# Denominator division and the split of Wo inside the attention, expert weights split without GpSimd, and expert outputs scattered per tile

### Which function is being tuned?

```python
h = _layernorm(x) * (1 + ca) + sa
x = x + ga * attention_0(h)          # 16 heads, causal softmax, then out @ Wo.T + bo
h = _layernorm(x) * (1 + cb) + sb
# experts: logits = h @ w_gate; top 2; softmax of the two logits
#          inter = silu(h @ wi_0[e]) * (h @ wi_1[e]); out = inter @ wo[e]; sum of two, weighted
x = x + gb * experts(h)
h = _layernorm(x) * (1 + ca1) + sa1
x = x + ga1 * attention_1(h)         # softmax(q k) v, then out @ Wo + bo
h = _layernorm(x) * (1 + cb1) + sb1
x = x + gb1 * feed_forward(h)
```

### What does the change do?

`divide` is gone. In the attention, VectorE inverts the denominators as they lie (`share`, all 128 rows and 512 columns, in pieces of 256) and multiplies, ScalarE makes the high part and GpSimd the low part, for a group some items after it was computed; the last groups follow behind the last item. Wo and x are loaded near the end of the attention and Wo is split there; the bias product of the projection is made of split operands and follows the first tile. The low parts of the expert weights are made by VectorE (`low`): groups 0 at the end of the layer norm, 1 at the start of the routing chain, 2 behind the second logit, 3 behind the lists of places; ScalarE makes group 0's high parts ahead of the layer norm's evictions; the loads are split into an early part (in the projection) and a late one (behind its last product). In the tile phase each tile's output is scattered by an indirect transfer to the row of its token and choice, so that the way back is eight plain transfers. Cut to its core:

```diff
             for p in range(2):
+                sp.wait_ge(s_st[p], NI * 16 * DMAS)
+            ld.load(sp)
+            for p in range(2):
                 result(NI - 1, p)
+            sp.wait_ge(s_s2, NI * 2 * N_S2)
+            ld.load_x(sp)
             for p in range(2):
...
+            def low_part(i, c):
+                pool.wait_ge(s_ohi, i * NH + c + 1)
+                part = slice(c * QC, (c + 1) * QC)
+                nc.gpsimd.tensor_tensor(o_lo[:, i, part], q_all[:, i, part], o_hi[:, i, part].bitcast(F32),
+                                        ALU.subtract).then_inc(s_olo, 1)
...
+            def high_part(i, c):
+                act.wait_ge(s_div, (i * NH + c + 1) * CUT)
+                part = slice(c * QC, (c + 1) * QC)
+                nc.scalar.activation(o_hi[:, i, part], q_all[:, i, part], ACT.Copy).then_inc(s_ohi, 1)
+
             def item(i, p, prev, nxt):
                 for s, (c, tb) in enumerate(STEPS):
                     at = max(0, tb * P - c * QC)
+                    if s == 9 and p == 0 and i >= 2:
+                        high_part(i - 2, 1)
+                    if s == 9 and p == 1 and i >= 1:
+                        high_part(i - 1, 0)
                     if s >= PTS or prev is not None:
...
             body(NI - 1, False, True)
             store(NI - 1, 1, 1)
+            ld.high(nc.scalar)
+            high_part(NI - 2, 1)
+            for c in range(NH):
+                high_part(NI - 1, c)
...
+            def share(i, c):
+                for p in range(2):
+                    dve.wait_ge(s_res[p], (i + 1) * 64)
+                for u in range(CUT):
+                    part = slice(c * QC + u * PIECE, c * QC + (u + 1) * PIECE)
+                    nc.vector.reciprocal(k_all[:, i, part], k_all[:, i, part]).then_inc(s_inv, 1)
+                for u in range(CUT):
+                    part = slice(c * QC + u * PIECE, c * QC + (u + 1) * PIECE)
+                    dve.wait_ge(s_inv, (i * NH + c) * CUT + u + 1)
+                    nc.vector.tensor_tensor(q_all[:, i, part], q_all[:, i, part], k_all[:, i, part],
+                                            ALU.mult).then_inc(s_div, 1)
+
...
                     maxima(*it, N_AHEAD, N_S1)
+                    if it[1] == 0 and i >= 2:
+                        share(i - 2, 1)
+                    if it[1] == 1 and i >= 1:
+                        share(i - 1, 0)
...
+            ld.low(nc.vector)
+            share(NI - 2, 1)
+            share(NI - 1, 0)
+            share(NI - 1, 1)
+            dve.wait_ge(s_ohi, NI * NH)
+            part = slice(QC, 2 * QC)
+            nc.vector.tensor_tensor(o_lo[:, NI - 1, part], q_all[:, NI - 1, part], o_hi[:, NI - 1, part].bitcast(F32),
+                                    ALU.subtract).then_inc(s_olo, 1)
 
...
+    def high(self, act):
+        act.wait_ge(self.s_w, 16)
+        act.activation(self.wo_hi[:, :, :], self.wo[:, :, :], ACT.Copy).then_inc(self.s_whi, 1)
+
+    def low(self, dve):
+        dve.wait_ge(self.s_whi, 1)
+        dve.tensor_tensor(self.wo_lo[:, :, :], self.wo[:, :, :], self.wo_hi[:, :, :].bitcast(F32),
+                          ALU.subtract).then_inc(self.s_wlo, 1)
...
+                late_load(sp)
+                sp.wait_ge(s_ps, NT)
+                late.load(sp, late.LATE)
 
...
+                if n == 0:
+                    pe.wait_ge(s_vbb, 2)
+                    for k in range(KC):
+                        for r, (v, w) in enumerate(((vbb_hi, wo_hi), (vbb_hi, wo_lo), (vbb_lo, wo_hi))):
+                            mm = nc.tensor.matmul(psum[4][:, :], v[:, k, :], w[:, k, :],
+                                                  start=(k == 0 and r == 0), stop=(k == KC - 1 and r == 2))
+                    mm.then_inc(s_bp, 1)
...
-    GROUPS = ((4, 5), (6, 7), (0, 1, 2, 3))
+    GROUPS = ((4, 5, 6), (7, 0), (1,), (2, 3))
+    LATE, EARLY = (4, 5, 6, 7), (0, 1, 2, 3)
...
     def high(self, act, group):
         for e in self.GROUPS[group]:
             act.wait_ge(self.s_wi[e], 16)
+            if e in self.EARLY:
+                act.wait_ge(self.s_saved, 16)
             act.activation(self.hi[:, e, :], self.raw[e][:, :], ACT.Copy).then_inc(self.s_whi, 1)
+
+    def low(self, dve, group):
+        for e in self.GROUPS[group]:
+            dve.wait_ge(self.s_whi, self.ORDER.index(e) + 1)
+            dve.tensor_tensor(self.lo[:, e, :], self.raw[e][:, :], self.hi[:, e, :].bitcast(F32),
+                              ALU.subtract).then_inc(self.s_wlo, 1)
...
-            def store(j):
-                sp.wait_ge(s_out, j + 1)
-                sp.dma_start(moe.d_outs[j * P:(j + 1) * P, :], out[j % 2][:, :]).then_inc(s_st[j % 2], 16)
-
...
-                    store(j - 3)
-            for j in range(TILES - 3, TILES):
-                store(j)
+            sp.wait_ge(s_up, TILES)
             for g in range(NT // 4):
                 sp.dma_start(x[:, 4 * g:4 * g + 4, :], d_res[:, 4 * g:4 * g + 4, :]).then_inc(s_back, 16)
+            for i in range(2):
+                sp.wait_ge(s_st[i], 16 * ((TILES - i + 1) // 2))
+            for g in range(NT // 4):
+                for s in range(2):
+                    sp.dma_start(got[s][:, 4 * g:4 * g + 4, :],
+                                 moe.d_outs[s * TOK + g * QC:s * TOK + (g + 1) * QC, :].rearrange("(n p) d -> p n d", p=P)
+                                 ).then_inc(s_got[g], 16)
 
...
+            pair = SEATS[:, 0:TILES]
+            v.tensor_scalar(spare[:, :], pair, 0.5, None, ALU.is_lt)
+            link(v.tensor_scalar(second[:, :], pair, TOK + 0.5, float(TOK), ALU.is_gt, ALU.mult))
+            link(tt(dump[:, :], pair, spare[:, :], ALU.add))
+            v.scalar_tensor_tensor(out=ids[:, :], in0=dump[:, :], scalar=-1.0, in1=second[:, :], op0=ALU.add,
+                                   op1=ALU.subtract).then_inc(s_ids, 1)
             v.tensor_copy(wts[:, :], SEATS[:, TILES:2 * TILES]).then_inc(s_wts, 1)
-
-            last = moe.ORDER[E - 1]
-            dve.wait_ge(moe.s_whi, E)
-            tt(moe.lo[:, last, :], moe.raw[last][:, :], moe.hi[:, last, :].bitcast(F32), ALU.subtract).then_inc(s_dlo, 1)
+            link(tt(spare[:, :], spare[:, :], beyond, ALU.mult))
+            v.scalar_tensor_tensor(out=seats[:, :], in0=dump[:, :], scalar=-1.0, in1=spare[:, :], op0=ALU.add,
+                                   op1=ALU.add).then_inc(s_ids, 1)
+            moe.low(nc.vector, 3)
...
+            pool.wait_ge(s_ids, 2)
+            AHEAD = 7
+            for i in range(TILES + AHEAD):
+                j = i - AHEAD
+                if i < TILES:
+                    if i >= RING:
+                        pool.wait_ge(s_xt, i - RING + 1)
+                    nc.gpsimd.indirect_dma_start(row[i % RING][:, :], None, moe.d_rows[:, :],
+                                                 bass.IndirectOffsetOnAxis(ap=ids[:, i:i + 1], axis=0)
+                                                 ).then_inc(s_in[i % RING], 16)
+                if j >= 0:
+                    pool.wait_ge(s_out, j + 1)
+                    nc.gpsimd.indirect_dma_start(moe.d_outs[:, :],
+                                                 bass.IndirectOffsetOnAxis(ap=seats[:, j:j + 1], axis=0),
+                                                 out[j % 2][:, :], None).then_inc(s_st[j % 2], 16)
 
```

More of the change, by code:

```diff
@@ L651, in ring_order, with attention @@
     return order
-def attention(nc, ctx, t, sem, psum, q_all, k_all, v_all, stack_at, name):
+def attention(nc, ctx, t, sem, psum, q_all, k_all, v_all, stack_at, name, o_lo, o_hi, ld):
     TAIL = 128
@@ L677, in attention @@
          "seen", "split", "ve", "init", "s1", "max", "nm", "mt", "row", "s2", "exp", "sel", "pv", "od", "nch"))
+    s_inv, s_div, s_ohi, s_olo = (sem(f"{name}_{n}") for n in ("inv", "div", "ohi", "olo"))
     NI = B * KC
     DMAS = 12
+    CUT = 2
+    PIECE = QC // CUT
     ORDER = ring_order(2 * NI - 1)
@@ L993, in _ @@
             body(NI - 1, True)
[L997 to L1078, removed]
@@ L1089, in __init__ @@
+class ProjectionLoads:
+    def __init__(self, t, name, layer, d_Wo, d_bo, x, x_src):
+        self.wo = t.at(f"{name}_wo", [P, KC, D], F32, 128)
+        self.wo_lo = t.at(f"{name}_wo_lo", [P, KC, D], FR, 128)
+        self.wo_hi = t.at(f"{name}_wo_hi", [P, KC, D], FR, 136)
+        self.bo = t.at(f"{name}_bo", [P, D], F32, 144)
+        self.s_w, self.s_b, self.s_whi, self.s_wlo, *self.s_x = t.s_proj[layer]
         self.x, self.x_src, self.d_Wo, self.d_bo = x, x_src, d_Wo, d_bo
     def load(self, sp):
-        sp.dma_start(self.wo[:, :, :],
-                     self.d_Wo.rearrange("(k p) n -> p k n", p=P)).then_inc(self.s_w, 16)
@@ new lines, in high, with output_projection @@
+    def high(self, act):
[5 more added lines that the diff above has]
+                          ALU.subtract).then_inc(self.s_wlo, 1)
+def output_projection(nc, ctx, t, sem, psum, o_lo, o_hi, ld, layer, name, prefetch=None, late=None, late_load=None):
```

(59 more changed lines are left out.)

106 lines of the change are left out of this document (40 added, 66 removed).

### What does the profiler show before the change?

How to read it: one execution, slowest core, us unless ns; L and a number is a source line. 1 busy time by engine, 2 the same in 40 slices (tenths; PEclk the granted TensorE clock), 3 DMA queues, 4 the chain that set the end, 5 groups by cost and what they waited for, 6 DMA issues and landing times. The chain is left out here.

```text
span 2301.8 us, 26644 instructions
## 1 busy us (share of the span) xinstructions
PE 1940.0 (84%) x8992; PEld 1352.5 (59%) x8992; DVE 1204.9 (52%) x2676; ACT 790.5 (34%) x1502; POOL 498.4 (22%) x624
## 2 busy tenths in 40 slices
PE   4586999999684599966997999998847999999996
PEld 2464455555473577824874545454625888888885
DVE  3456565656465554545325656564694444444443
ACT  0213555555306155503003555554105111111111
POOL 0000332332334311150002233321510111111111
PEclk7687999999897699987997999999978999999998
DMA  9002334433316266673004343433303000000001
GB/s 312 1 1 56 74 91 93 93 91 74 115 43 254 83 211 205 190 245 128 1 1 92 74 110 74 110 74 96 129 4 125 28 5 24 28 27 27 28 1 73
DMA packets 82863, 200.76 MB, mean 87 GB/s; under 512 B 27248, under 2 KB 27760, under 8 KB 79920
## 3 DMA queue, kind: packets, MB, share of 16 engines
q1 hardware_dynamic: 77056, 180.54, 26.5%
q0 software_dynamic: 5680, 18.62, 2.6%
HBM read 100.80 MB, written 31.20 MB: 57 GB/s over the span
## 5 line engine op out<-in xcount | busy, mean ns | idle before, releaser
L911 ACT ACTIVATE at_pt<-bank 128x512 f32<-128x512 f32 (+3 forms) x768 | 320.3, 495 | 236.8 <-PE bank L842 236.4
L947 DVE CUSTOM_DVE_ANT_0 bank<-bank,neg_row 128x128 f32<-128x128 f32 (+3 forms) x512 | 241.8, 514 | 245.0 <-PE bank L807 245.0
L807 PE MATMUL bank<-at_ks,at_qs 96*128 96x512 f32 (+3 forms) x768 | 263.5, 386 | 47.0 <-DMA at_ks<-at_kh 32.0
L832 PE MATMUL bank<-at_pt,at_ve 128*64 128x512 f32 (+3 forms) x1536 | 289.6, 498 | 0.0
L842 PE MATMUL bank<-at_qs,at_ks 128*128 128x512 f32 (+3 forms) x768 | 265.3, 385 | 28.5 <-ACT at_pt L911 25.9
L842 PEld LDWEIGHTS bank<-at_qs,at_ks 128*128 128x128 f32 x768 | 138.3, 190 | 171.5 <-issue 75.3
L745 POOL TENSOR_SCALAR_AFFINE_SELECT at_pt<-at_pt 128x256 f32<-128x256 f32 x256 | 104.0, 406 | 537.3 <-ACT at_pt L911 535.7
L1734 PE MATMUL bank<-h_l1b_hi,ffn_whi 128*128 128x512 f32 x512 | 200.3, 391 | 9.8 <-DVE h_l1b_lo L1862 9.8
L807 PEld LDWEIGHTS bank<-at_ks,at_qs 96*128 96x128 f32 x768 | 147.2, 196 | 97.8 <-issue 32.6
L1734 PE MATMUL bank<-h_l1b_lo,ffn_whi 128*128 128x512 f32 x512 | 200.1, 391 | 0.0
L1734 PE MATMUL bank<-h_l1b_hi,ffn_wlo 128*128 128x512 f32 x512 | 199.9, 390 | 0.0
(11 more groups left out here) (316 smaller groups left out, 3432.0 us busy)
## 6 DMA issues: line engine op xcount, KB each, us to landing
moe_wo<-in_L_ffn_wo SPq DMA_DIRECT2D x39, 512.0 KB, 4.1
at_qs<-at_qh SPq DMA_DIRECT2D x128, 128.0 KB, 2.3
at_ks<-at_kh SPq DMA_DIRECT2D x128, 128.0 KB, 2.4
wmod_ring<-in_L_wmod SPq DMA_DIRECT2D x12, 1024.0 KB, 13.3
expert_outs<-moe_out SPq DMA_DIRECT2D x39, 256.0 KB, 3.0
at_ks<-at_kl SPq DMA_DIRECT2D x64, 128.0 KB, 2.3
at_qs<-at_ql SPq DMA_DIRECT2D x64, 128.0 KB, 2.4
k_l<-at_res SPq DMA_DIRECT2D x64, 128.0 KB, 2.4
```

The lines of the kernel that those rows point to most:

```text
L807: nc.tensor.matmul(bank(n, u)[:, 0:cols], qs[n % 2][0:3 * HD, a, q * P:(q + 1) * P], ks[n % 2][0:3 * HD, a, c * QC:c * QC + cols], start=T ...
L832: mm = nc.tensor.matmul(POD[c][64 * a:64 * a + 64, at:QC], ve[p][:, tb, a, :], pt[s % PTS][:, a, at:QC], start=(tb == 0), stop=(tb == 4 * ...
L911: nc.scalar.activation(pt[s % PTS][:, a, at:QC], PS2[u % 3][:, at:QC], ACT.Exp).then_inc(s_exp, 1)
L947: nc.vector.tensor_tensor_reduce(out=here, in0=here, in1=t.neg_row[:, QC - n:QC], scale=-1.0, scalar=3e38, op0=ALU.add, op1=ALU.min, accum ...
```

### How long did it take before?

| what | value |
|---|---|
| time before, median of 3 (lowest to highest) | 2305.61 us (2301.17 to 2307.51) |
| the profiled execution's own time | 2303.56 us |
| its span in the trace, granted TensorE clock | 2301.8 us, 0.92 |
| busy TensorE / VectorE / ScalarE / GpSimd | 84% / 52% / 34% / 22% |
| span 585 to 636 us (end of attention 0, `divide`): TensorE busy, granted clock | 34.29 of 51 us, 0.80 |
| span 684 to 777 us (layer norm, routing): TensorE busy, granted clock | 44.40 of 93 us, 0.65 |
| span 777 to 990 us (39 tiles): TensorE busy, granted clock | 193.13 of 213 us, 0.97 |
| span 990 to 1040 us (gather back, residual): TensorE busy, DMA share | 33.72 of 50 us, 0.71 |
| span 1598 to 1640 us (`divide` of layer 1): TensorE busy, granted clock | 25.46 of 42 us, 0.84 |
| VectorE TENSOR_TENSOR 128x512 / split of 128x2048 | 0.69 us / 2.29 us |
| ScalarE copy 128x512 / 128x2048 | 0.63 us / 1.90 us |
| GpSimd TENSOR_TENSOR 128x512 | 1.29 us |

### What did the forecast say?

TensorE was taken to bound the attention and the tiles, with chains setting the end between them. The terms -20 - 20 + 10 - 11 - 6 = -47 us gave 2258 us, range 2232 to 2288.

### Faster or slower?

Faster: a run takes 2.3% less time than it did.

The changed kernel took 2253.15 us (median of 4 runs, 2250.18 to 2254.91) against 2306.56 us before (4 runs): a ratio of 0.9771, 95% interval 0.975 to 0.9792. It is faster by 53.4 us.

| stage | before | after | difference |
|---|---|---|---|
| start to first Exp of attention 0 | 227.9 | 224.7 | -3.2 |
| attention 0, first to last Exp | 360.8 | 371.7 | +10.9 |
| last Exp to first `op_tmp` of the projection | 47.8 | 28.9 | -18.9 |
| projection, layer norm, to the logits on VectorE | 72.2 | 71.6 | -0.6 |
| routing: logits to the first product of the first tile | 78.5 | 55.9 | -22.5 |

What follows compares the result with a forecast made beforehand.

Steps and rivals of the forecast that it cites:

- 20 us for each layer: Between attention and projection: tail, tile and bias take about 29 us in place of 49, 20 us off in each layer.
- the tail: Behind the last attention item: split of Wo, three `share` calls on VectorE and two splits of 128x512, some 18 us.
- 10 us were charged: In the attentions: the added `share` calls, with copies on ScalarE and GpSimd, cost 5 us each, 10 us in all.
- mostly fit: Between attention items: the other `share` calls, 4.2 us each, mostly fit VectorE's 4.32 us wait for the next scores.
- 11 us were forecast: Routing chain: 20 us off without GpSimd's splits, 9 us given back, so 11 us remain as gain.
- 20 us off: Routing chain: GpSimd's splits of 4.5 us each held up VectorE's small operations; without them 20 us are saved.
- gave back 9 us: Routing chain: splits put on VectorE, later loads of four experts and the longer index chain cost 9 us.
- -6 us were forecast: Way back: eight plain transfers still move 8 MB, VectorE needs 2.1 us per token tile; it ends about 6 us sooner.
- the tiles would stay TensorE's: Tile phase: TensorE still bounds the tiles, with no change of time in the sum.
- The other side: Slower case: dearer reciprocals overrun the gap, late expert loads cost 20 us; about 2320 us; slower by over 0.3%: 0.06.

### Why the time was right while two terms were not

The sum forecast -47 us, and -53.4 us were measured. The time lay in the range, but partly by luck, as two wrong terms nearly cancelled: the attention cost 11.6 us more than charged, and the routing gained 11.5 us more. In the traces the forecast's terms come to -42.7 us; the stages that it put at nothing add -6.1 us, and the rest is that one execution of each kernel was profiled.

*The main cause.* The largest part is the division of the attention's outputs by their denominators, taken off the path between attention and projection. From the end of the attention's last Exp to the first result that VectorE takes from the projection (`op_tmp`) pass 28.9 and 29.3 us in the two layers, in place of 47.8 and 45.2. The attentions, which now do this work, took part of these 34.8 us back. With the division alone put back into a block of its own the kernel took 2274.34 us against 2253.15, so its net worth is 21.2 us. The other two parts that were put back cost less: 14.3 us for the expert loads and GpSimd's weight splits together, and 11.0 us for the ordered store of the expert outputs with its gathers, of which its trace puts only 5.8 there. The forecast had 20 us for each layer. In layer 0 it came close: a reciprocal of 256 columns was estimated at 1.7 us and took 1.72, and the tail from the last store to the first product came out at 17.9 us where 18 were estimated. Layer 1 was put at the same 20 us by the same code and gave 15.9: its stretch had been 2.6 us shorter to begin with.

*The attention: 10 us were charged, 21.6 us measured.* The step that failed is that the reciprocals and multiplies would "mostly fit" into VectorE's wait of 4.32 us between two items; it looked at length alone. Their 4.05 us do fit: undisturbed items last 22.95 us as before. What was left out is that GpSimd casts the next group's operands in some of these gaps. In six of them the cast met the multiplies, and the two took 1.5 to 2.3 us in place of 0.69. TensorE then waited 0.6 to 1.2 us, its granted clock fell from 1.00 to 0.50 for some microseconds, and the item was 2 to 4 us late: 16.4 us in sum. With these multiplies moved to another place and no work taken away, none of the six was left, and the kernel took 2237.64 us. A further 4.1 us of the 21.6 lie in the first item of each attention, before any of the added work, where the granted clock rose from 0.50 to 1.00 some 5 us later than in the kernel before. Runs with the same attention code had this rise early or late, so no run shows that it belongs to the change.

With the multiplies moved, the attentions were still 5.9 us longer in sum than before (365.5 and 361.8 us against 360.8 and 360.6), in five items of 23.5 to 25.1 us behind waits of 0.26 to 0.56 us for the transfers of the next operands. Why these transfers came late was not isolated, and stays open.

*The routing: 11 us were forecast, 22.5 us measured.* The forecast took 20 us off for VectorE held by GpSimd, and gave back 9 us for VectorE's own splits, the late loads and the longer index chain. The step that failed here is twofold: little of the giving back came, and the 20 us had another cause besides. On the first: layer norm took 10.0 us to its first eviction (9.9 before), the index chain to the first gather grew by 1.0 us, and the splits ahead of the places ran while VectorE waited. From the first gather to the first turned token pass 8.6 us (8.1 before); with the splits behind the seats on GpSimd it is 4.95, so there they do cost 3.7 us. On the second: behind the table of places it was the hold: VectorE, held by GpSimd's splits, took 17.3 us from there to the first seat before and 4.9 after, and 17.3 again with the loads and GpSimd's splits put back. Ahead of it VectorE was not last in the kernel before: TensorE, which turns the token rows, was. ScalarE waited 12.12 us for the first of these rows to be stored, behind four expert weights in the same queue, and it had two high parts to make before its first row. Putting GpSimd's splits back alone there lengthened VectorE's chain by 7.1 us and shortened what came behind by 6.0, since VectorE had been waiting there. Putting the loads back alone gave 3.6 of the 11.7 us that this stretch had lost, so moving them, which the forecast had booked as a cost, was a gain. The other 8.2 us, by the traces ScalarE's order of work and the longer wait that came with it, were undone by no run.

*The way back and the tiles: -6 us were forecast, -7.0 us measured,* as -11.4 and +4.4. That the tiles would stay TensorE's held in the middle, where its products took 200.7 us (199.2 before); at the end the last eviction waited 3.60 us for a scatter to land.

*The other side.* The forecast's way to a slower kernel did not happen: the reciprocals fit the gap, and layer norm and routing were not held up by the loads. Its 2320 us also do not follow from its own terms: 28 calls of 3 us (26 lie in the loop), with 20 us for the loads and the other gains kept, would give some 2350 us.

What the forecast could have seen: in the attention of before, GpSimd's cast stands inside the gap in which VectorE waits (GpSimd, then VectorE), and ScalarE's list of waits shows the 12.12 us for the rows next to the held operations.

```profile
325.76 1.04 POOL L729 CAST at_qh<-h_l0a 128x1024 fp32r<-128x1024 f32 x1 [0.96 <-issue]
```

```profile
327.12 0.30 DVE L947 CUSTOM_DVE_ANT_0 bank<-bank,neg_row 128x128 f32<-128x128 f32 x1 [4.33 <-PE bank L807]
```

### What carries over to other kernels?

A gap on VectorE is free only for operations that nothing beside it holds up: before work is put there, look at what GpSimd does in the same microseconds, and give multiplies of two SBUF operands a place away from its tensor operations. When several chains run side by side to one product, the held one is not the one that sets the time unless it ends last; look for the last wait of the engine that joins them. A wait of TensorE of about one microsecond cost two to four here, through the clock that was granted behind it. And an attention that is repeated with the same code can differ by some microseconds, so compare its items one by one before a difference of sums is put down to an edit.

### What did the runs show of the hardware?

Some VectorE operations were held until the GpSimd instruction beside them had ended. Beside GpSimd's splits of 128x2048 (4.50 us each), a TENSOR_SCALAR of 16 columns took 4.41 us (0.17 alone) and a TENSOR_TENSOR of 16 columns 4.13 us, one held operation for each split. RECIPROCAL was not held: one of 16 columns, begun 0.11 us behind the start of the third split, took its 0.25 us, and all 64 of 128x256 in the attentions took 1.69 to 1.75 us, some of them beside GpSimd's copies. The page "SBUF — State Buffer" of the Trainium skill, section "Who interferes with whom", says that the shared port pair is an exclusive lock held for the whole instruction, that a `tensor_tensor` with both inputs in SBUF contends with GpSimd's reads, and that `tensor_scalar` can enter the modes that contend; by that rule, the traces agree.

TensorE's granted clock fell to 0.50 (1.2 GHz) behind a wait of 1.16 us for a free bank, where it had run at 1.00 before the wait. In the kernel before, whose items had no such wait, the items of both attentions took 22.9 to 23.1 us. The length of the one wait does not tell by itself: with the multiplies moved, the clock fell in the same way behind waits of 0.26 and 0.56 us for a transfer, and stayed at 1.00 behind three of 0.28 to 0.30 us.
